# A graph layer and a 30-step feed-forward: another node order, x on two queues, the first norm's factors on POOL

**Profiler page.** One profiled execution on the slowest core, in us unless ns is written; L12 is line 12 of the kernel. 1 busy time (PEld: TensorE's weight loads), 2 busy tenths in 40 slices (PEclk: granted clock), 3 DMA queues, 4 the chain that ended last, 5 costly groups with the idle time before them and its releaser, 6 DMA issues.

```text
span 1426.9 us, 35412 instructions
## 1 busy us (share of the span) xinstructions
PE 1254.6 (88%) x12322; PEld 901.2 (63%) x12323; DVE 988.0 (69%) x2058; ACT 772.5 (54%) x1648; POOL 1014.6 (71%) x850
## 2 busy tenths in 40 slices
PE   0787787888788777599999999999999999999998
PEld 0677677777777775465655656655655656655657
DVE  6543333333333337788888888888888888888887
ACT  4100000000000004888888888888888888888882
POOL 2677777777777763577777777777777777777786
PEclk9755555555555559899999999999999999999999
DMA  7333333333333330000000000000000000000003
GB/s 199 116 104 108 104 107 105 107 105 107 105 106 105 106 102 1 1 2 1 0 0 0 0 0 0 0 0 0 0 0 0 0 0 0 0 0 0 0 1 91
DMA packets 31073, 63.65 MB, mean 45 GB/s; under 512 B 7343, under 2 KB 18436, under 8 KB 30980
## 3 DMA queue, kind: packets, MB, share of 16 engines
q0 software_dynamic: 18816, 51.41, 12.6%
q1 hardware_dynamic: 11738, 10.96, 2.7%
q10 hardware_dynamic: 426, 0.40, 0.1%
HBM read 56.33 MB, written 6.41 MB: 44 GB/s over the span
## 4 chain that ended last, share of the span: by engine, by line
PE 55%; POOL 1%; issue 1%; DVE 0%; ACT 0%; POOLq 0%; DVEq 0%; ACTq 0%
PE ps L908 32%; PE ps L936 12%; PE ps L781 10%; PE ps L924 1%; POOL gath L379 1%; POOL x_sb L367 1%; POOL rstep L374 0%; DVE work L739 0%; DVE iota_f L742 0%; ACT gath L452 0%; DVE x_sb L756 0%; DVE gath L730 0%; ACT numT L460 0%; POOLq L280 0%; DVE vstep L747 0%
## 5 line engine op out<-in xcount | busy, mean ns | idle before, releaser
L379 POOL TENSOR_TENSOR gath<-work,iota_f 128x896 f16<-128x896 f32 x210 | 398.2, 1896 | 212.7 <-DVE iota_f L742 212.7
L348 POOL DMA_INDIRECT gath<-ln_scratch,idx x392 | 372.0, 949 | 150.6 <-issue 140.2
L836 PE MATMUL ps<-onehot,gath 128*128 128x64 f32 x1568 | 339.5, 400 | 96.7 <-DVE onehot L630 62.7
L836 PEld LDWEIGHTS ps<-onehot,gath 128*128 128x128 f32 x1568 | 327.2, 310 | 118.8 <-DVE onehot L630 79.2
L908 PE MATMUL ps<-iota_f,w 128*128 128x448 f16 x1624 | 373.4, 352 | 4.7 <-POOL gath L379 4.7
L730 DVE SCALAR_TENSOR_TENSOR gath<-ps,b,gath 128x448 f32<-128x448 f32 x406 | 277.5, 683 | 98.9 <-ACT gath L452 85.4
L452 ACT ACTIVATE gath<-ps,bcol 128x448 f32<-128x448 f32 x406 | 254.5, 627 | 31.7 <-PE ps L908 9.6
L427 ACT COPY lnT<-ps 128x224 f32<-128x224 f32 x28 | 9.7, 346 | 459.0 <-PE ps L781 459.0
L908 PEld LDWEIGHTS ps<-iota_f,w 128*128 128x128 f16 x1624 | 155.4, 97 | 118.8 <-issue 6.9
L742 DVE TENSOR_TENSOR iota_f<-numT,ps 128x896 f16<-128x896 f32 x210 | 226.8, 1080 | 0.0
L739 DVE TENSOR_TENSOR work<-numT,ps 128x896 f32<-128x896 f32 x210 | 226.1, 1077 | 0.0
(11 more groups left out here) (118 smaller groups left out, 868.2 us busy)
## 6 DMA issues: line engine op xcount, KB each, us to landing
gath<-ln_scratch,idx POOLq DMA_INDIRECT x392, 2.7
ln_scratch<-work SPq DMA_DIRECT2D x7, 448.0 KB, 6.0
x_sb<-in_x_dram SPq DMA_DIRECT2D x6, 448.0 KB, 10.6
out_dram<-x_sb SPq DMA_DIRECT2D x6, 448.0 KB
x_sb<-in_x_dram SPq DMA_DIRECT2D x1, 336.0 KB
out_dram<-x_sb SPq DMA_DIRECT2D x1, 336.0 KB
w_raw<-in_L_gnn_W_self_dram SPq DMA_DIRECT2D x1, 256.0 KB, 2.9
w_raw<-in_L_gnn_W_neigh_dram SPq DMA_DIRECT2D x1, 256.0 KB, 3.4
```

What stands on the lines that cost most here:

```text
L348: nc.gpsimd.indirect_dma_start(out=gath[:, r, :], out_offset=None, in_=ln1_dram[:, :], in_offset=bass.IndirectOffsetOnAxis(ap=idx[:, r:r + ...
L379: nc.gpsimd.tensor_tensor(loT[:, g, :, :], hnT[:, g, :, :], hiT[:, g, :, :], ALU.subtract).then_inc(s_lo, 1)
L836: mm = nc.tensor.matmul(psB[:, j % 2, c * W:(c + 1) * W], rows, onehot[:, j % 2, h, :], start=(h == 0), stop=(h == 1))
```

**Starting point.**

| what | value |
|---|---|
| time, median of 3 runs (lowest to highest) | 1427.96 us (1427.68 to 1428.32) |
| the profiled execution's own time | 1428.9 us |
| its span | 1426.9 us |
| busy PE / DVE / ACT / POOL | 1254.6 / 988.0 / 772.5 / 1014.6 us |
| first gather issued | 41.10 us |
| first product of `numT` with the neighbour weights | 536.94 us |

**Task.**

```python
def _layernorm(x, axis=-1, eps=1e-05):
    m = jnp.mean(x, axis=axis, keepdims=True)
    v = jnp.var(x, axis=axis, keepdims=True)
    return (x - m) / jnp.sqrt(v + eps)
...
weighted = x[row] * edge_weight[:, None]
num = jax.ops.segment_sum(weighted, col, num_segments=N)
wsum = jax.ops.segment_sum(edge_weight, col, num_segments=N)
wsum = jnp.maximum(wsum, EPS_WSUM)
neigh = num / wsum[:, None]
out = x @ W_self.T + neigh @ W_neigh.T + bias
nrm = jnp.maximum(jnp.linalg.norm(out, axis=-1, keepdims=True), EPS_NORM)
return out / nrm
...
def step(h, _):
    h = h + 0.01 * jnp.tanh(h)
    h = h * jax.nn.sigmoid(h)
    h = _layernorm(h, ln_w, ln_b)
    h = jnp.einsum('bsc,dc->bsd', h, W) + b
    return (h, None)
...
x = x + _L0_gnn_ref(_layernorm(x, axis=-1), edge_index, edge_weight, L0_gnn_W_self, L0_gnn_W_neigh, L0_gnn_bias)
x = x + _L0_ffn_ref(_layernorm(x, axis=-1)[None], L0_ffn_ln_w, L0_ffn_ln_b, L0_ffn_W, L0_ffn_b)[0]
```

**Modification.** Node p*28+t now sits on partition p of tile t, so partition p holds 28 rows that follow each other in DRAM, and a group is 4 KB in a row per partition. 111 partitions are full and the 112th has 17 rows. Each group of x is loaded as partitions 0 to 95 by SP's queue and 96 to 110 by ACT's; the 112th partition is one transfer of its own. The 97-row pieces of the edge tables are cut into 96 rows and 1 row; the edge weights move from ACT's queue to SP's. The factors of the first norm are made by POOL (a power and two small operations per group) and no longer by ACT's square root and DVE's reciprocal, and POOL's clearing of `numT` comes after them. ACT normalizes the rows of groups 0 to 4, DVE those of groups 5 and 6. PE reads `numT` for a tile with a step of 28 columns. The stores are cut like the loads.

```diff
+    PA = 96
+    PB = N // NT
+    REST = N - PB * NT
...
+        NA = 5
+        LASTG = (REST - 1) // GT
...
+        def row_blocks(dram):
+            return dram[0:PB * NT, :].rearrange("(p t) c -> p t c", t=NT)
+        def last_partition(dram):
+            return dram[PB * NT:N, :].rearrange("(a t) c -> a t c", a=1)
...
             rest = table[RQ * EG:(GROUPS - 1) * EG].rearrange("(r k) -> r k", k=EG)
-            eng.dma_start(tile[0:RQ - 1, 1, :], rest).then_inc(s, 16)
+            eng.dma_start(tile[0:PA, 1, :], rest[0:PA, :]).then_inc(s, 16)
+            eng.dma_start(tile[PA:RQ - 1, 1, :], rest[PA:RQ - 1, :]).then_inc(s, 16)
...
             for g in range(NG):
-                if g == NG - 1:
-                    sp.wait_ge(s_touch, 2)
-                move_rows(sp, x, x_sb, g, s_x[g], False)
+                sp.dma_start(x_sb[0:PA, rows_of(g), :], row_blocks(x)[0:PA, rows_of(g), :]).then_inc(s_x[g], 16)
             load_edges(sp, dst, small_i, s_dst)
             fill_edges(sp, dst, small_i, s_dst)
+            sp.wait_ge(s_dve, 1)
+            load_edges(sp, edge_weight, rows_w, s_wts)
...
-            ln1_out = ln1_dram.rearrange("(t p) c -> p t c", p=P)
+            ln1_out = ln1_dram.rearrange("(p t) c -> p t c", t=NT)
             for g in range(NG):
-                if g < NG - 1:
+                if g < NA:
                     sp.wait_ge(s_ln1, (g + 1) * GT)
                 else:
-                    sp.wait_ge(s_ln1v, GT)
+                    sp.wait_ge(s_ln1v, (g - NA + 1) * GT)
                 sp.dma_start(ln1_out[:, rows_of(g), :], work[:, rows_of(g), :]).then_inc(s_ln1w, 16)
...
-                move_rows(sp, out, x_sb, g, s_out, True)
+                sp.dma_start(row_blocks(out)[0:PA, rows_of(g), :], x_sb[0:PA, rows_of(g), :]).then_inc(s_out, 16)
+                sp.dma_start(row_blocks(out)[PA:PB, rows_of(g), :], x_sb[PA:PB, rows_of(g), :]).then_inc(s_out, 16)
+                if g == LASTG:
+                    sp.dma_start(last_partition(out), x_sb[PB:P, 0:REST, :]).then_inc(s_out, 16)
...
+            pool.wait_ge(s_cst, 3)
+            for g in range(NG):
+                rows = rows_of(g)
+                pool.wait_ge(s_var, g + 1)
+                nc.gpsimd.tensor_tensor(rstd[:, rows], var[:, rows], mhalf[:, :], ALU.pow).then_inc(s_rec0, 1)
+                pool.wait_ge(s_rec0, 2 * g + 1)
+                nc.gpsimd.tensor_tensor(sd[:, rows], mv[:, rows, 0], rstd[:, rows], ALU.mult).then_inc(s_rec0, 1)
+                pool.wait_ge(s_rec0, 2 * g + 2)
+                nc.gpsimd.tensor_scalar(shift[:, rows], sd[:, rows], -1.0, SHIFT, ALU.mult, ALU.add).then_inc(s_rec, 1)
+
             nc.gpsimd.memset(numT[:], 0.0).then_inc(s_num, 1)
-
             pool.wait_ge(s_ln1w, 16 * NG)
...
-            load_edges(act, src, src_i, s_src)
-            fill_edges(act, src, src_i, s_src)
-            act.wait_ge(s_dve, 1)
-            load_edges(act, edge_weight, rows_w, s_wts)
-            def deviation(g):
-                act.wait_ge(s_var, g + 1)
-                nc.scalar.activation(sd[:, rows_of(g)], var[:, rows_of(g)], ACT.Sqrt).then_inc(s_sd, 1)
-            deviation(0)
-            for g in range(NG - 1):
-                deviation(g + 1)
-                act.wait_ge(s_rec, 3 * g + 3)
+            act.dma_start(x_sb[PB:P, 0:REST, :], last_partition(x)).then_inc(s_xe, 16)
+            for g in range(NG):
+                if g == LASTG:
+                    load_edges(act, src, src_i, s_src)
+                    fill_edges(act, src, src_i, s_src)
+                    act.wait_ge(s_touch, 2)
+                act.dma_start(x_sb[PA:PB, rows_of(g), :], row_blocks(x)[PA:PB, rows_of(g), :]).then_inc(s_x[g], 16)
+            for g in range(NA):
+                act.wait_ge(s_rec, g + 1)
                 for t in range(g * GT, (g + 1) * GT):
                     nc.scalar.activation(work[:, t, :], x_sb[:, t, :], ACT.Identity, bias=shift[:, t:t + 1],
                                          scale=rstd[:, t:t + 1]).then_inc(s_ln1, 1)
...
             x_stats(0)
             for g in range(NG):
                 if g + 1 < NG:
                     x_stats(g + 1)
-                x_factors(g)
+                if g >= NA:
+                    dve.wait_ge(s_rec, g + 1)
+                    for t in range(g * GT, (g + 1) * GT):
+                        nc.vector.tensor_scalar(work[:, t, :], x_sb[:, t, :], rstd[:, t:t + 1], shift[:, t:t + 1],
+                                                ALU.mult, ALU.add).then_inc(s_ln1v, 1)
...
-            dve.wait_ge(s_rec, 3 * NG)
-            for t in range(NT - GT, NT):
-                nc.vector.tensor_scalar(work[:, t, :], x_sb[:, t, :], rstd[:, t:t + 1], shift[:, t:t + 1],
-                                        ALU.mult, ALU.add).then_inc(s_ln1v, 1)
             group_tables()
...
+            num_tile = numT[:, :, 0:NT * P].rearrange("p k (n t) -> p k t n", t=NT)
...
-                    mm = nc.tensor.matmul(psN[0:P, t % ZB, 0:C + 1], numT[:, k, t * P:(t + 1) * P], neighT[:, k, :],
+                    mm = nc.tensor.matmul(psN[0:P, t % ZB, 0:C + 1], num_tile[:, k, t, :], neighT[:, k, :],
                                           start=(k == 0), stop=(k == KC - 1))
```

More of the change, by code:

```diff
@@ L50, in gnn_ffn_kernel @@
     B = GT * P
-    FULL = (NT - 1) * P
-    TAIL = N - FULL
-    TAIL_A = 96
+    PA = 96
+    PB = N // NT
+    REST = N - PB * NT
     W = 64
@@ L67, in gnn_ffn_kernel @@
     assert GT == 4 and NG == 7 and SPAN >= N + W and SPAN >= NT * P and NT == NG * GT and C == 256 and 0 < LAST <= EG
-    assert GROUPS % RG == 0 and RING % SEG == 0 and 1 << W_SHIFT == W and TAIL_A < TAIL <= P and NT == 2 * BODIES
+    assert GROUPS % RG == 0 and RING % SEG == 0 and 1 << W_SHIFT == W and PA < PB == P - 1 and NT == 2 * BODIES
     ln1_dram = nc.dram_tensor("ln1_scratch", [NT * P, C], F32, kind="Internal").ap()
@@ L162, in gnn_ffn_kernel @@
         s_x = [sem(f"x_loaded_{g}") for g in range(NG)]
+        s_xe = sem("x_last_partitions_loaded")
         s_par = sem("parameters_loaded")
@@ L203, in gnn_ffn_kernel @@
         s_var = sem("x_variance_ready")
-        s_sd = sem("deviation_ready")
+        s_rec0 = sem("x_rstd_chain")
         s_rec = sem("x_rstd_ready")
@@ L324, in _ @@
                 sp.wait_ge(s_res, 2 * g + 2)
-                move_rows(sp, out, x_sb, g, s_out, True)
-            sp.wait_ge(s_out, 16 * (NG + 2))
+                sp.dma_start(row_blocks(out)[0:PA, rows_of(g), :], x_sb[0:PA, rows_of(g), :]).then_inc(s_out, 16)
+                sp.dma_start(row_blocks(out)[PA:PB, rows_of(g), :], x_sb[PA:PB, rows_of(g), :]).then_inc(s_out, 16)
+                if g == LASTG:
+                    sp.dma_start(last_partition(out), x_sb[PB:P, 0:REST, :]).then_inc(s_out, 16)
+            sp.wait_ge(s_out, 16 * (2 * NG + 1))
             sp.wait_ge(s_ln1w, 16 * NG)
@@ L421, in _ @@
             for first, end, tiles in RUNS[0:2]:
-                act.wait_ge(s_ln1v, GT)
+                act.wait_ge(s_ln1v, (NG - NA) * GT)
                 with act.Fori(first, end) as i:
@@ L498, in _ @@
             nc.vector.memset(touch[:], 0.0).then_inc(s_touch, 1)
-            nc.vector.memset(x_sb[:, NT - 1, :], 0.0).then_inc(s_touch, 1)
+            nc.vector.memset(x_sb[PA:P, REST:NT, :], 0.0).then_inc(s_touch, 1)
             nc.vector.memset(zero_col[:], 0.0).then_inc(s_pad, 1)
@@ L512, in group_tables @@
             def group_tables():
-                dve.wait_ge(s_dst, 64)
+                dve.wait_ge(s_dst, 80)
                 nc.vector.tensor_copy(rows_d[0:RQ, :, :], small_i[0:RQ, :, :]).then_inc(s_tabE, 1)
@@ L532, in x_stats @@
                 tiles = range(g * GT, (g + 1) * GT)
-                dve.wait_ge(s_x[g], 16 if g < NG - 1 else 48)
+                dve.wait_ge(s_x[g], 32)
+                if g == 0:
+                    dve.wait_ge(s_xe, 16)
                 for t in tiles:
@@ L540, in x_stats @@
                 nc.vector.tensor_scalar(var[:, rows_of(g)], mv[:, rows_of(g), 1], LN_EPS, None, ALU.add).then_inc(s_var, 1)
[L542 to L550, removed]
             per = GROUPS * 2
@@ L558, in _ @@
                     x_stats(g + 1)
-                x_factors(g)
+                if g >= NA:
[3 more added lines that the diff above has]
+                                                ALU.mult, ALU.add).then_inc(s_ln1v, 1)
                 if g == 0:
-                    dve.wait_ge(s_src, 64)
+                    dve.wait_ge(s_src, 80)
                     nc.vector.tensor_copy(rows_s[0:RQ, :, :], src_i[0:RQ, :, :]).then_inc(s_idxE, 1)
@@ L798, in _ @@
             mm.then_inc(s_tabT, 1)
-            pe.wait_ge(s_wts, 48)
+            pe.wait_ge(s_wts, 64)
             transpose_table(psB[:, 1, :], rows_w).then_inc(s_tabT, 1)
```

**Outcome.** New time over old: 0.9982, so close to no change.

Over 22 runs each the kernel took 1426.5 us where the kernel before took 1428.6 us: ratio 0.9982, 95% interval 0.9976 to 0.9989, so it is faster by 0.18%, about 2 us. The forecast was 1417.5 us, with a range from 1412.5 to 1423 us. The time lies outside the range, and within 0.2% of the kernel before, which had a chance of 0.04.

The account below looks back on a forecast made before the run. The chain from loading x to the first gather was taken to bound the start, with gathers at POOL's pace behind it. About 11.5 us gained, tenths at most from stores, 1 us allowed against: 1417.5 us, range 1412.5 to 1423 us.

Parts of the forecast that it names:

- hides behind the last write: At the start on POOL: the clearing of numT now ends near 28 us, during the last scratch write.
- DVE's statistics run without the gap: At the start on DVE: statistics go on at about 2 us a group, with ACT's rows starting at about 9 us.
- DVE's rows ending near 23.5 us: At the start on DVE: its last rows end near 23.5 us where they ended at 32.6 us.
- the first gather at 28 to 31 us: POOL's first gather, at 41.10 us before, comes at 28 to 31 us: 10 to 13 us gained, say 11.5.
- the stalls and their cure: Queues at the start: 97-row pieces hold ACT 9.10 us and SP 8.36 us; 96+1 rows cure it, SP free by about 18 us.
- the gathers' own pace: On POOL behind the first gather: 392 gathers take 491 us in all, so an earlier start should reach the end.
- the step of 28 columns: Neighbour product on PE: slightly slower weight loads are free under 403 ns matmuls; 1 us allowed.
- weight loads three times as long: Neighbour product, the slower case: 560 ns a load adds some 26 us, time about 1443 us; chance of slower 0.04.

**Why the prediction was wrong.**

**The main cause.** Most of what the change won at the start it gave back there, and the larger part of that by one line of order: POOL's clearing of `numT` (5.43 us) was put behind the factors, and so ran exactly while DVE made its last four rows, which all others waited for. They took 6.44 us in place of the 1.38 us of the four before them, and DVE's rows ended at 34.3 us where 23.5 us had been forecast. With the clearing put back to the start, and nothing else changed, the rows took 1.38 us, the first gather came at 34.18 us and not 38.49 us, and the ratio to the kernel before fell from 0.9982 to 0.9946. The next part is the wait for the edge sources, below. The forecast's middle was a first gather at 29.6 us (41.10 less the 11.5 us gained); it came 8.9 us later, and 6.6 us of that came back with the clearing early and the sources converted two groups later: first gather at 31.85 us, ratio 0.9935 (0.9916 to 0.9955).

**The step that failed first: "hides behind the last write".** The prediction let POOL's clearing, moved behind the factors, end near 28 us while the last write was under way, and gave it no cost. With its 5.4 us it would have begun near 22.6 us by that, beside DVE's last rows, forecast to end at 23.5 us; the prediction did not ask whether the two can run side by side. The kernel before had shown that they can hold each other up. In its timeline POOL cleared `numT` at its start, and DVE worked beside it:

```profile
4.28 5.42 POOL L339 MEMSET numT<- 128x6400 f32 x1
...
5.47 1.41 DVE L535 BATCH_NORM_STATS2 st<-x_sb 112x6 f32<-112x256 f32 x4 [3.04 <-DMA x_sb<-in_x_dram]
6.91 0.38 DVE L538 BATCH_NORM_AGGREGATE mv<-st 112x2 f32<-112x6 f32 x4
7.33 2.40 DVE L540 TENSOR_SCALAR var<-mv 112x4 f32<-112x4 f32 x1
```

Four statistics ran at their usual 1.4 us during the clearing, but the first small tensor_scalar, usually 0.17 us, took 2.40 us and ended when the clearing did, at 9.7 us. It cost nothing there, since ACT was held until 14.8 us anyway. DVE's rows are tensor_scalar operations too, and in the changed kernel the first of the last four began at 27.90 us, 0.1 us behind the clearing, and lasted 5.48 us, until the clearing was over at 33.23 us; the other three took 0.4 us each. The Trainium skill says this on its page "SBUF — State Buffer", section "Who interferes with whom": tensor_scalar is among the operations that can need the pair of ports that DVE shares with GpSimd, and whichever starts first holds the pair for its whole instruction. This case's traces agree: 5.06 us more beside a clearing of 5.43 us, and no delay for the four statistics shown.

**The second step: "DVE's statistics run without the gap".** The forecast let DVE go through the groups at about 2 us each. It met a new gap. DVE's order has the conversion of the edge sources between the statistics of groups 1 and 2, and the change issued the sources on ACT's queue behind four of its pieces of x and the last partition. They landed at 14.9 us, and DVE stood 5.00 us. With the conversion two groups later in DVE's order the first gather came 2.52 us earlier, not 5, since DVE then still waited 2.08 us for the same sources. With the sources loaded ahead of x the wait moved to x itself (6.30 us) and nothing was won. The prediction had looked at how long each queue is held by issuing, and not at when the data lands while both queues load x.

**The third: DVE's rows ending near 23.5 us, and the first gather at 28 to 31 us.** With both delays mended, the rows ended near 26.2 us and the gathers began at 31.85 us. The 5.7 us between them are within the 4.5 to 7.5 us that the forecast allowed there, so what was still too good was the rows' own end, by 2.6 us. In that kernel DVE still waited 1.09 us for the sources and 0.25 us for a group of x that was complete at 16.06 us; what the rest of the 2.6 us is made of was not priced. Nor is it settled whether rows or transfers set the bound near 32 us: with the parameter loads moved behind the scratch writes the gathers followed the rows by 4.5 us and not 5.7 us, but the rows ended 0.77 us later, and the time did not fall.

**What was right: the stalls and their cure.** The prediction read the two queues' waits of 9.10 us and 8.36 us as the 97-row pieces being served badly, and 96+1 rows as the cure. The kernel before, with those pieces cut into 96+1 rows and nothing else changed, had its first gather at 32.18 us and a ratio of 0.9937 (0.9918 to 0.9956). That is 8.9 us at the first gather; all other parts of the change together put it back by 6.3 us (38.49 less 32.18). Even with the clearing early and the sources later, the whole change did no better than this cut alone (31.85 us and 0.9935). What the node order, the second queue for x and the factors on POOL are worth one by one was not run. The trace of before shows how such pieces were served, in its DMA engines from 0 to 40 us in slices of 1 us:

```profile
DMA  0169999999999991000010199764459999999961
GB/s 0 26 151 332 290 258 263 261 269 254 268 278 280 269 271 54 24 24 25 24 33 24 48 255 298 217 191 106 103 109 380 385 383 375 358 344 353 333 217 40
```

From 15 to 22 us the engines are busy for less than two tenths of the time, mostly less than one, and move 24 to 54 GB/s, mostly 24, where they had moved 254 to 290 GB/s just before. By the page "DMA: Bandwidth & Descriptors" of the Trainium skill, section "Why a DMA increments its semaphore by 16 and not by 1", a transfer is split over the largest number of engines up to 16 that divides its outer size; for 97 that is one engine. The trickle of 24 GB/s agrees, and so does the cure. In the changed kernel the same view has no such hole: its engines are busy for seven tenths or more of each slice from 3 to 26 us.

**Also right: the gathers' own pace, and the step of 28 columns.** The gathers run at 1.25 us each whenever they start, so the start decides most of the end: over all eight kernels the span less the first gather's time lies between 1383.3 and 1387.9 us. The neighbour product, which reads `numT` with a step of 28 columns, was allowed 1 us. Its weight loads became longer (279 ns for 186 ns), and a group of 16 matmuls on PE took 3.83 us for 3.73 us, while PE still waited 1.59 us for DVE ahead of it. The 1 us was enough (the stage's matmuls were busy for 28.5 us in place of 27.8 us), and weight loads three times as long, by which the time could have become longer, did not come about.

**What to carry to other kernels.**

When work of POOL is moved, look at what DVE does at its new place, and look in the trace before for a DVE instruction that takes many times its usual length beside POOL's: it can show which operations exclude each other, even where it costs nothing yet. A wait in an engine's program order holds all that stands behind it, so place a conversion where its data has surely landed, counting what every queue has asked for by then. When a change has several parts, price each alone: here the smallest part, a cut of 97 rows into 96 and 1, was worth more than all together.

**What the runs showed that was not expected.**

- Rows of 4 KB did not load faster than rows of 1 KB. In the kernel before with only the 97-row pieces cut (x in 1 KB rows) the DMA engines moved 233 to 285 GB/s from 5 to 15 us; in the changed kernel with the clearing early and the sources later (4 KB) 213 to 266 GB/s from 5 to 16 us. Both figures count all that moved, the edge tables too.
- The second queue's share was small. By the packets in the changed kernel's trace, ACT's queue moved about 51 KB a us from 3 to 15 us and SP's about 214 KB, so that a fifth of what moved was ACT's. The sources, which ACT had asked for between 3.2 and 5.2 us, were converted only at 14.93 us, though no more than 257 KB of x stood ahead of them in ACT's own queue.
- A step of 28 fp32 columns made a weight load of 112 columns longer, from a median of 176 ns to 275 ns, and this stayed hidden under the matmuls.
